# Cross attention with heads in pairs: 64-row halves in fp32r, maxima over two banks, steps two at a time

## What was changed

Two heads form a pair. Keys and queries are split into two fp32r parts each (three products, 48 rows), and each head takes 64 rows of the array: rows 0 to 63 for one, 64 to 127 for the other, in a slot and in `qall`. The rows of the maxima, two parts now, go there by DMA, not by transposes and copies. The maxima are made for both heads of a pair in two banks, which one DVE instruction reduces, in turn with single heads in a third bank. PE's loop does two steps at a time: scores, maxima, scores, maxima, then the weighing of two earlier steps. Queries are projected once with tokens on the partitions and turned, not stored to DRAM and spread. More of the maxima are made ahead of the loop. POOL, not DVE, makes the low parts of chunks 3 to 7. The weights of the last stages are loaded later, behind all key rows.

```diff
-UNITS = 8
-STEPS = H * UNITS
-TASKS = 16
-ROWS = 6 * HD
-AUX = 4
-K_PARTS = (0, 0, 0, 1, 1, 2)
-Q_PARTS = (2, 1, 0, 1, 0, 0)
-SLOTS = 4
-RAW = 2
-PARTS = 5
-HALF = S // 2
+PAIRS = H // 2
+STEPS_A_PAIR = KT // 2
+STEPS = PAIRS * STEPS_A_PAIR
+ROWS = 64
+PART0 = 16
+K_PARTS = (0, 1, 0)
+SLOTS = 3
+RAW = 3
+PARTS = 4
+LAG = 2
...
+def maximum_events():
+
+
+    units = [(p, kc, qt) for p, lo, hi in PIECES + FILLS for kc in range(lo, hi) for qt in range(NQ)]
+    events = []
+    for k in range(0, len(units), 3):
+        mine = units[k:k + 3]
+        events.append(("both", *mine[0]))
+        if len(mine) > 1:
+            events.append(("one", *mine[1], 0))
+        if len(mine) > 2:
+            events.append(("both", *mine[2]))
+        if len(mine) > 1:
+            events.append(("one", *mine[1], 1))
+    return events
...
+EARLY = {(3, 0): 2, (3, 1): 2, (4, 0): 2, (4, 1): 2, (5, "keys"): 2, (5, 0): 2, (5, 1): 2, (6, "keys"): 2, (6, 0): 2, (6, 1): 2,
+         (7, "keys"): 2, (7, 0): 2, (7, 1): 2, (8, 0): 2, (8, 1): 2, (9, 0): 3, (9, 1): 3}
+AHEAD = 2
+BEFORE_LOOP = sum(EARLY.values()) + AHEAD
+DOUBLES = STEPS // 2
+HALF_PAIR = STEPS_A_PAIR // 2
+def loop_table():
+
+
+    rest, last = MAXIMA[BEFORE_LOOP:], DOUBLES - HALF_PAIR - 2
+    table, done = [], 0
+    for d in range(DOUBLES + 2):
+        upto = len(rest) * min(d + 1, last) // last
+        mine, done = rest[done:upto], upto
+        first, second = mine[:-1], mine[-1:]
+        if d % HALF_PAIR == 1 and d > HALF_PAIR:
+            second = second + [("turn", d // HALF_PAIR - 1)]
+        table.append((first, second))
+    return table
...
+            def max_rows(p):
+                sp.wait_ge(sem("mt_ready"), p + 1)
+                for g in range(2):
+                    for j in range(2):
+                        sp.dma_start(qall[ROWS * g + 1 + j:ROWS * g + 2 + j, p, :].bitcast(F32).rearrange("o (q t) -> o q t", t=NQ),
+                                     mt[:, p % 2, j, g, :].bitcast(F32)).then_inc(sem(f"max_rows{p % 2}"), 16)
...
+            fill(7, 0)
+            max_rows(5)
+            fill(7, 1)
+            for s in range(SLOTS):
+                for half in range(2):
+                    sp.wait_ge(sem(f"filled{s}{half}"), FILLED * 2)
+            late_loads = [(aqT, AqT), (akT, AkT), (avT, AvT), (aoT, AoT), (gT, gateT), (gu, guT)]
...
+            max_rows(6)
+            max_rows(7)
...
+            def split_low(c):
+                pool.wait_ge(sem("ctx_highs"), c + 1)
+                pool.tensor_tensor(ctx_low[c % PARTS][:, :, :], ctx_raw[c % RAW][:, :, :], ctx_high[c % PARTS][:, :, :],
+                                   ALU.subtract).then_inc(sem("ctx_lows_pool"), 1)
+
+            for c in range(LOWS_BY_DVE, NCH):
+                split_low(c)
...
+            def max_block(bank, p, kc, qt, g):
+                rows = slice(ROWS * g, ROWS * (g + 1))
+                return pe.matmul(ps[:, bank, :], qall[rows, p, qt::NQ],
+                                 kslot[p % SLOTS][rows, kc * CH:(kc + 1) * CH], start=True, stop=True)
+
+            def ring_event(n):
+                e = EVENTS[n]
                 if n == 0:
-                    pe.wait_ge(sem("q_rest"), NC)
-                    pe.wait_ge(sem("q_rows"), Q_ROWS)
-                    pe.wait_ge(sem("slot_ones"), 1)
-                if ORDER[n] in RUN_START:
-                    pe.wait_ge(sem(f"piece{RUN_START[ORDER[n]]}"), SLOT_FILL)
-                    pe.wait_ge(sem(f"mask_row{h}"), 16)
-                if k == 0 and h >= 2:
-                    pe.wait_ge(sem(f"slot_filled{h % SLOTS}"), SLOT_FILL * (h // SLOTS + (h % SLOTS >= 2)))
-                    pe.wait_ge(sem(f"mask_row{h % SLOTS}"), 16)
-                if n >= 2:
-                    pe.wait_ge(sem("max_read"), n - 1)
-                slot = h % SLOTS
-                pe.matmul(ps[:, 4 + n % 2, :], qall[0:ROWS + 1, h, qt * P:(qt + 1) * P],
-                          kslot[slot][0:ROWS + 1, kc * CH:(kc + 1) * CH], start=True, stop=True).then_inc(sem("s1_done"), 1)
-
-            def turn_max(h):
-                pe.wait_ge(sem("mt_parts"), 4 * h + 4)
-                if h >= 2:
-                    pe.wait_ge(sem("o_reduced"), h - 1)
-                bank = ps[ROWS:ROWS + AUX, 6 + h % 2, 0:P].bitcast(BF16)
-                for qt in range(NQ):
-                    m = transpose(bank[:, qt * P:(qt + 1) * P], mt[:, h % 2, qt, :], identb[:, :], tile_position=(0, ROWS))
-                m.then_inc(sem("mt_turned"), 1)
+                    pe.wait_ge(sem("q_by_act"), 2)
+                    pe.wait_ge(sem("q_by_dve"), 2)
+                if n in FIRST_OF:
+                    i = FIRST_OF[n]
+                    if i < len(PIECES):
+                        pe.wait_ge(sem(f"piece{i}"), FILLED)
+                    else:
+                        p, lo, _ = FILLS[i - len(PIECES)]
+                        pe.wait_ge(sem(f"filled{p % SLOTS}{lo // (NCH // 2)}"), FILLED * (fills_before(p) + 1))
+                    if i < 2 or i == len(PIECES):
+                        pe.wait_ge(sem(f"mask_row{e[1]}"), 32)
+                if BEFORE[n] >= 0:
+                    pe.wait_ge(sem("ring_read"), BEFORE[n] + 1)
+                if e[0] == "both":
+                    max_block(4, *e[1:], 0)
+                    max_block(5, *e[1:], 1).then_inc(sem("ring_made"), 1)
+                elif e[0] == "one":
+                    max_block(6, *e[1:]).then_inc(sem("ring_made"), 1)
+                else:
+                    pe.wait_ge(sem("acc_copied"), e[1] + 1)
+                    for qt in range(NQ):
+                        m = transpose(ps[:, 6, qt * P:(qt + 1) * P], accS[:, qt::NQ], ident[:, :])
+                    m.then_inc(sem("ring_made"), 1)
...
             def scores(s):
-                h, u = divmod(s, UNITS)
+                p, u = divmod(s, STEPS_A_PAIR)
                 if u == 0:
-                    pe.wait_ge(sem("qrow_ready"), h + 1)
+                    pe.wait_ge(sem(f"max_rows{p % 2}"), 64 * (p // 2 + 1))
                 if s == 0:
                     pe.wait_ge(sem("v_evacuated"), NCK)
-                    pe.wait_ge(sem("k_rest"), NCK)
+                    pe.wait_ge(sem("k_low"), NCK)
                 if s >= 2:
                     pe.wait_ge(sem("exp_done"), s - 1)
-                for j in range(4):
-                    kt = 4 * u + j
-                    m = pe.matmul(ps[:, 2 * (s % 2) + j // 2, (j % 2) * T:(j % 2 + 1) * T],
-                                  kslot[h % SLOTS][:, kt * P:(kt + 1) * P], qall[:, h, :], start=True, stop=True)
+                for j in range(2):
+                    for g in range(2):
+                        rows = slice(ROWS * g, ROWS * (g + 1))
+                        kt = 2 * u + j
+                        m = pe.matmul(ps[:, 2 * (s % 2) + g, j * T:(j + 1) * T],
+                                      kslot[p % SLOTS][rows, kt * P:(kt + 1) * P], qall[rows, p, :], start=True, stop=True)
                 m.then_inc(sem("s2_done"), 1)
 
             def weigh(s):
-                h, u = divmod(s, UNITS)
+                p, u = divmod(s, STEPS_A_PAIR)
                 pe.wait_ge(sem("exp_done"), s + 1)
                 if s == 0:
                     pe.wait_ge(sem("acc_zero"), 1)
                     pe.wait_ge(sem("v_ones"), 1)
-                if u == 0:
-                    pe.wait_ge(sem("qrow_ready"), h + 1)
-                for j in range(4):
-                    m = pe.matmul(ps[32 * j:32 * j + HD + 1, 6 + h % 2, 0:T], vall[:, h, 4 * u + j, :],
-                                  pT[s % 2][:, j, :], start=u == 0, stop=u == UNITS - 1, tile_position=(0, 32 * j))
+                if u == 0 and p >= 2:
+                    pe.wait_ge(sem("acc_copied"), p - 1)
+                for g in range(2):
+                    for j in range(2):
+                        i = 2 * g + j
+                        m = pe.matmul(ps[32 * i:32 * i + HD + 1, 7, (p % 2) * T:(p % 2 + 1) * T], vall[:, 2 * p + g, 2 * u + j, :],
+                                      pT[s % 4][:, i, :], start=u == 0, stop=u == STEPS_A_PAIR - 1, tile_position=(0, 32 * i))
                 m.then_inc(sem("pv_done"), 1)
...
+                for t in range(NQ):
                     for c in range(NC):
-                        m = pe.matmul(ps[:, 4 + g, 0:T], wq_sb[:, c, g * P:(g + 1) * P], sxnT[:, c, :], start=c == 0, stop=c == NC - 1)
-                    m.then_inc(sem("q_proj"), 1)
-
+                        m = pe.matmul(ps[:, 5, t * D:(t + 1) * D], sxnT[:, c, t * P:(t + 1) * P], wq_sb[:, c, :], start=c == 0, stop=c == NC - 1)
+                m.then_inc(sem("q_proj"), 1)
...
+            for d in range(DOUBLES + 2):
+                first, second = LOOP[d]
+                if d < DOUBLES:
+                    scores(2 * d)
+                for _ in first:
+                    ring_event(made)
+                    made += 1
+                if d < DOUBLES:
+                    scores(2 * d + 1)
```

(175 more changed lines are left out.)

393 lines of the change are left out of this document (159 added, 234 removed).

## The computation

```python
def cross_attention(query, context, mask, Wq, bq, Wkv, bkv, Wout, bout, num_heads):
    q = query @ Wq + bq                    # 256 x 256 for one batch element
    kv = context @ Wkv + bkv               # 4096 x 512
    ...
    scores = jnp.einsum('bhid,bhjd->bhij', q, k) * scale
    scores = jnp.where(mask[:, None, None, :], -jnp.inf, scores)
    attn = jax.nn.softmax(scores, axis=-1)
    out = jnp.einsum('bhij,bhjd->bhid', attn, v)
    return out.transpose(0, 2, 1, 3).reshape(b, sq, d) @ Wout + bout
...
x = x + cross_attention(layernorm(x), ctx_1024, ...)
x = x + recurrence(layernorm(x))
x = x + experts(layernorm(x))
```

## Baseline

| | |
|---|---|
| time, median of 3 runs | 346.83 us (346.78 to 347.53) |
| the profiled execution's own time | 346.97 us |
| its span, slowest core | 345.2 us |
| PE busy | 319.3 us (92%) |
| PE weight loads | 169.9 us (49%) |
| DVE busy | 237.2 us (69%) |
| ACT busy | 200.3 us (58%) |
| POOL busy | 54.0 us (16%) |
| chain that ended last | PE 79%, issue 10%, DVE 5%, DMA 3% |

### One profiled run, no edit

How to read it: one execution, slowest core, us unless ns; L and a number is a source line. 1 busy time by engine, 2 the same in 40 slices (tenths; PEclk the granted TensorE clock), 3 DMA queues, 4 the chain that set the end, 5 groups by cost and what they waited for, 6 DMA issues and landing times.

```text
span 345.2 us, 6143 instructions; the slowest of 8 cores (342.0 to 345.2 us)
## 1 busy us (share of the span) xinstructions
PE 319.3 (92%) x2425; PEld 169.9 (49%) x2425; DVE 237.2 (69%) x413; ACT 200.3 (58%) x270; POOL 54.0 (16%) x115
## 2 busy tenths in 40 slices
PE   0359999998999999999999999999999989989996
PEld 0348989872444444444443444444444335645554
DVE  1486746677888888888888888888888204466351
ACT  2245866632667676666667667667667882370132
POOL 1263484310009100000000000000000000000000
PEclk9978988998999999999999999999999999996999
DMA  7532653018589944154154154043100000000000
GB/s 165 145 106 75 166 147 105 34 43 137 65 139 299 275 129 69 25 93 76 18 91 80 15 91 85 18 84 77 17 2 2 0 2 0 2 0 0 3 0 15
DMA packets 11932, 24.99 MB, mean 72 GB/s; under 512 B 3104, under 2 KB 7296, under 8 KB 10304
## 3 DMA queue, kind: packets, MB, share of 16 engines
q1 hardware_dynamic: 11488, 24.34, 32.7%
q10 hardware_dynamic: 416, 0.26, 0.3%
HBM read 11.45 MB, written 0.52 MB: 35 GB/s over the span
## 4 chain that ended last, share of the span: by engine, by line
PE 79%; issue 10%; DVE 5%; DMA 3%; ACT 1%; POOL 0%; POOLq 0%; SPq 0%
PE ps L466 20%; PE ps L430 20%; PE ps L453 17%; PE ps L407 7%; PE ps L395 7%; DMA ctx_raw<-in_ctxT 3%; PE ps L380 3%; PE ps L640 2%; PE ps L478 2%; DVE pm L891 1%; PE ps L651 1%; ACT pT L747 1%; DVE ctx_low L849 1%; PE ps L532 1%; DVE sxn L845 1%
## 5 line engine op out<-in xcount | busy, mean ns | idle before, releaser
L891 DVE TENSOR_REDUCE pm<-ps 128x1 f32<-128x512 f32 x256 | 171.5, 689 | 30.5 <-PE ps L430 30.4
L747 ACT ACTIVATE pT<-ps 128x1024 f32<-128x1024 f32 x128 | 131.0, 1024 | 55.9 <-PE ps L453 55.5
L430 PE MATMUL ps<-kslot,qall 97*128 97x512 bf16 x256 | 98.9, 388 | 1.6 <-DVE pm L891 1.2
L466 PE MATMUL ps<-pT,vall 128*17 128x256 f32 x1024 | 80.2, 385 | 0.9 <-ACT pT L747 0.8
L453 PE MATMUL ps<-qall,kslot 100*128 100x256 bf16 x512 | 77.4, 273 | 0.0
L453 PEld LDWEIGHTS ps<-qall,kslot 100*128 100x128 bf16 x512 | 48.0, 97 | 20.2 <-issue 3.6
L430 PEld LDWEIGHTS ps<-kslot,qall 97*128 97x128 bf16 x256 | 24.6, 96 | 56.1 <-DVE pm L891 39.3
L466 PEld LDWEIGHTS ps<-pT,vall 128*17 128x17 f32 x1024 | 17.0, 95 | 39.7 <-issue 35.9
L331 POOL CAST mt<-nm 128x2 bf16<-128x2 f32 x16 | 3.0, 187 | 176.6 <-DVE nm L896 176.6
L395 PE MATMUL ps<-ctx_high,wkv_high 128*128 128x512 f32 x32 | 15.7, 489 | 15.0 <-DVE ctx_low L849 13.9
L317 POOL TENSOR_TENSOR kp<-rest,kp 128x512 bf16<-128x512 f32 x16 | 20.5, 1301 | 23.9 <-ACT kp L673 23.8
(11 more groups left out here) (188 smaller groups left out, 291.8 us busy)
## 6 DMA issues: line engine op xcount, KB each, us to landing
kslot<-kp SPq DMA_DIRECT2D x84, 128.0 KB, 4.3
ctx_raw<-in_ctxT SPq DMA_DIRECT2D x8, 512.0 KB, 4.8
gu<-in_guT SPq DMA_DIRECT2D x1, 2304.0 KB, 13.0
kslot<-kp SPq DMA_DIRECT2D x18, 64.0 KB, 2.7
wd<-in_downT SPq DMA_DIRECT2D x1, 1152.0 KB, 14.6
qall<-q_parts SPq DMA_DIRECT2D x12, 64.0 KB, 2.7
wkv_sb<-in_Wkv SPq DMA_DIRECT2D x1, 512.0 KB, 5.7
q_parts<-qp SPq DMA_DIRECT2D x1, 384.0 KB, 3.0
```

What stands on the lines that cost most here:

```text
L430: pe.matmul(ps[:, 4 + n % 2, :], qall[0:ROWS + 1, h, qt * P:(qt + 1) * P], kslot[slot][0:ROWS + 1, kc * CH:(kc + 1) * CH], start=True, sto ...
L466: m = pe.matmul(ps[32 * j:32 * j + HD + 1, 6 + h % 2, 0:T], vall[:, h, 4 * u + j, :], pT[s % 2][:, j, :], start=u == 0, stop=u == UNITS - ...
L747: act.activation(pT[s % 2][:, :, :], ps[:, 2 * (s % 2):2 * (s % 2) + 2, :].rearrange("p a (j t) -> p (a j) t", j=2), ACT.Exp, scale=SCALE) ...
L891: dve.tensor_reduce(pm[:, par, qt, kc:kc + 1], ps[:, 4 + n % 2, :], AX.X, ALU.max).then_inc(sem("max_read"), 1)
```

## Measured

Slower: a run takes 2.2% more time than it did.

The kernel takes 355.13 us (10 runs, 353.6 to 356.25) against 347.26 us for the kernel before, measured beside it. The ratio is 1.0225, with a 95% interval of 1.0201 to 1.0249: 2.2% slower. The prediction was 312 us.

A forecast was written before the change was run, and what follows sets the result against it. The loop sets the time, PE bound before, with ACT and DVE close to binding after. 83 + 162 + 3 + 67 = 315 us, taken a little lower for possibly better-packed reductions: 312 us, range 290 to 332 us.

The forecast's parts named there:

- 83, 162 + 3 and 67 us: Whole kernel: first stage 83 us, loop 162 us, 3 us held up by late weights, unchanged tail 67 us.
- the two row halves run at the same time: PE in the loop: if 64-row halves overlap, scores and paired maxima cost about half per head.
- The rival by which the kernel would be slower: Halves do not overlap, fp32r loads show: two steps 3.2 us or more on PE, about 355 us; slower 0.06.
- most of the floors: Loop, two steps: PE about 2.1 us, ACT's two exponents 2.05 us; DVE's two-bank reduction about 1.22 us.
- the loop by a mean rate: Loop: 127 us of reductions at DVE 90% busy take 141 us; ten last double steps bring it to 162 us.
- the wait behind the late weights: Loop: late weights queue ahead of the maximum rows of pairs 6 and 7, perhaps holding it up some 3 us.
- the first stage: Ahead of the loop, 78 us before: more maxima make it 5 to 8 us longer, with some given back.

## Review

### Why the prediction was wrong

**The outcome and its main cause.** The kernel went from 347.26 to 355.13 us. Its attention loop is 15.6 us shorter (first to last exponent, mean of the cores: 198.6 to 183.0), and the stage ahead of it is 20.4 us longer (first exponent at 82.5, then 102.9 us). What makes it slower than before, and not level, is one wait in the loop: PE stood for 7.86 us at the seventh pair, for four rows of 1 KB that stand behind the weights of the last stages in SyncE's program. With these rows issued first the kernel took 345.82 us, a ratio of 0.998. What ate the rest of the gain is the longer first stage, and with the high parts of the context and the rows both sooner the kernel took 338.84 us, a ratio of 0.978. Against the terms of the forecast (83, 162 + 3 and 67 us, 315 in all) the means of the cores are 102.9 us for the first stage (19.9 over), 183.0 for the loop (18.0 over) and 63.2 for the rest (3.8 under); the slowest core and the time beyond its span add 6.0 us.

**Right: the two row halves run at the same time.** The prediction said that paired heads halve PE's work per head, if the halves overlap. In the timeline two score matmuls of different halves start together, and four take 0.51 us:

```profile
202.40 0.39 PE L513 MATMUL ps<-qall,kslot 64*128 64x256 f32 x2
```

PE's busy time for the scores fell from 77.4 to 65.5 us and for the maxima from 98.9 to 70.7 us. The Trainium skill, page TensorEngine Tiling (Array Packing), section Key Properties, says that different tiles can execute weight loads and matmuls in parallel. By that statement, the trace agrees: the two starts are at 202.40 us both. The rival by which the kernel would be slower, halves that don't overlap and 3.2 us for two steps at 355 us in all, met the time but not the reason: two steps take 2.9 us on average (183.0 / 63.5), and PE stands almost only for DVE and a DMA.

**Right: most of the floors.** A reduction of two banks was put at 1.22 us and took 1.223 us. Two steps were put at ACT's 2.05 us where nothing else binds, and take 1.96 us with no block. PE was put at 2.1 us for two steps; it is busy for 2.13 us with two blocks (2.33 us where the single block comes first), all of the double step, but for 2.63 us with three. The stage behind the loop changed by 0.7 us, though its 67 us, like the 78 us of the first stage, had been read off 8.6 us slices; by the exponents of the profiled core the borders before are 84.3 and 283.7 us, which leaves 61.5 us. In the page before ACT's digits are at eight tenths in slices 32 and 33, so the loop goes on until there. The two misreadings, 6.3 and 5.5 us, nearly cancel.

**Wrong: the loop by a mean rate.** The prediction took DVE as 90% busy, as two reductions of 689 ns in 1.53 us make it, and spread 127 us of reductions over the double steps: 141 us for 54 of them, 162 us in all. Without the wait for the rows the loop took 174 us. The failed step is the mean: a double step has two reductions or three. With two it takes 2.13 us. With three, the third block needs a bank that was filled in the same double step. In the double step of the timeline PE stands there until DVE has read the bank, and the weighing, whose exponentials were ready at 201.94 us, comes only at 204.35 us, behind the third block in PE's program. Such double steps take 2.94 or 3.49 us. With DVE reading only half of each bank these became 2.67 and 2.96 us, shorter by just the 0.26 and 0.53 us by which the reduction in question was shorter. So DVE's read is on the path there, though DVE is busy for only 49.0 of 60 us in mid-loop. The read is not all of it: of the 0.81 and 1.36 us that the third block adds, PE stands for 0.32 and 0.79 us, and some 0.5 us are its own work, which the half read left as it was. Over the loop PE stood for DVE for 18.5 us (9.5 + 4.8 + 4.2) in the kernel with the rows first.

**Wrong: the size of the wait behind the late weights.** The prediction named it and put it at some 3 us. It took 7.86 us, and the kernel lost 9.3 us by it. The rows were ready at 234.56 us; SyncE was then at the last four loads, 64 KB each, which took 7.35 us to issue, until 241.44 us. That is 6.9 us of delay, and the rows then landed some 5 us after their last issue in place of 2.0. The lower clock behind the wait (0.50 for 5.4 us) had no term either.

**Wrong: the first stage.** It was put at 5 to 8 us more, for the added maxima; it was 20.4 us more. The failed step is that it was costed by work added and not by who waits for whom. The low parts of chunks 3 to 7 went from DVE (1416 ns each) to POOL (2367 ns), and ACT makes the high parts later, behind the first values of a chunk, that of chunk 3 a whole chunk later than it did. PE stood up to 2.6 us for them, and its matmuls of 512 columns then started 0.43 us apart in place of 0.23. With the high parts one chunk sooner the first exponent came at 96.0 us. With the maxima of the second pair left out besides, it came at 88.8 us; with those left out alone it stayed at 104.6 us. So 6.9 us are the late low parts, which had no term, and 7.2 us the maxima of the second pair, which fit the 5 to 8 us put down for them. 6.3 us (88.8 - 82.5) are not split up, and their cause stays open. The 5.1 us that PE stands at the first scores for the first pair's rows are no loss of this change by themselves: the kernel before has 4.1 us from the end of its last maximum block ahead of the loop (80.2 us) to its first exponent (84.3 us), the kernel after 5.9 us (99.2 to 105.1 us). But there PE stood and the granted clock was 0.50 from 105 to 110 us, where the kernel before, with PE busy up to its first scores, had 1.00 from 84.3 us on; no run here takes that cost out by itself.

### What to carry to other kernels

Where a producer refills a buffer within one turn of a loop, the consumer's read lies on the path of that turn, less the work that the producer has between fill and refill; so cost a loop turn by turn, and for each engine. Putting independent work (here the weighing) between the fill and the refill is what this suggests; no run here tried it. Look in each DMA-issuing program for small, urgent transfers that stand behind large, patient ones: the order is free to change, and here it was worth more than the whole measured loss. When work moves to an engine that is idle, ask first whether its longer time for one piece (2.37 us for 1.42 us) fits ahead of the engine that waits for the piece, and start it a turn sooner if not.

### What was not expected of the hardware

- The time of a double step with three blocks is 2.26 us and the reduction of the refilled bank, in four cases to within 0.01 us, though PE's own work in it is 2.63 us.
- Leaving out work did not shorten the first stage. With 16 reductions and their matmuls less, chunks of the context took 10.4 us in place of 9.4 us on the core that was compared, and the granted clock from 40 to 60 us was 0.84 on the slowest core. In the kernel after, matmuls behind a pause of 2.6 us started 0.43 us apart, at the 1.2 GHz level, and later ones 0.23 us apart.
- SyncE took 7.35 us to issue four loads of 64 KB each, and 2.40 us for four of 1 KB; a program that issues DMAs is itself a queue. The same four loads took 1.91 us in the kernel before, where they came 9.5 us after the issue of the last large load, and 10.02 us with the rows first, where they came right behind it (5.0 us after it in the kernel after). Why their issue takes so long then, no run here shows.
